# A decoder layer over eight batches: the last pass without its next head, and a reordered end program

**Trace summary.** How to read it: one execution, slowest core, us unless ns; L and a number is a source line. 1 busy time by engine, 2 the same in 40 slices (tenths; PEclk the granted TensorE clock), 3 DMA queues, 4 the chain that set the end, 5 groups by cost and what they waited for, 6 DMA issues and landing times. The chain is left out here.

```text
span 1670.6 us, 16717 instructions
## 1 busy us (share of the span) xinstructions
PE 1375.8 (82%) x5672; PEld 825.9 (49%) x5672; DVE 1311.5 (79%) x1455; ACT 1006.1 (60%) x1576; POOL 874.3 (52%) x432
## 2 busy tenths in 40 slices
PE   5665787787899789897899789897899789888787
PEld 3444444454456445464456445564456445563354
DVE  3999688776988898878988898878988898873335
ACT  5543656547665676747765676748765676744522
POOL 0666266644766366644766266645766366640100
PEclk8776878797999899997999899998999899998998
DMA  6632532306322443306332342306332442300000
GB/s 232 227 126 101 180 126 101 112 30 230 122 103 76 145 161 101 110 31 229 126 113 75 144 160 100 108 31 230 133 105 75 138 167 100 111 28 0 13 0 26
DMA packets 64875, 188.97 MB, mean 113 GB/s; under 512 B 6304, under 2 KB 22560, under 8 KB 64832
## 3 DMA queue, kind: packets, MB, share of 16 engines
q1 hardware_dynamic: 64832, 188.43, 32.6%
HBM read 183.62 MB, written 4.78 MB: 113 GB/s over the span
## 5 line engine op out<-in xcount | busy, mean ns | idle before, releaser
L507 POOL TENSOR_TENSOR reg_a<-reg_a,cb 128x1024 f32<-128x1024 f32 (+1 forms) x256 | 608.3, 2383 | 337.0 <-DVE reg_a L1429 336.5
L1429 DVE TENSOR_TENSOR_SCAN reg_a<-reg_a,pb 128x1024 f32<-128x1024 f32 x256 | 585.0, 2285 | 31.4 <-ACT reg_a L1165 18.0
L1165 ACT ACTIVATE reg_a<-dt,neg_a 128x511 f32<-128x511 f32 x512 | 335.9, 712 | 53.3 <-DVE reg_a L1429 52.8
L802 PE MATMUL py<-ident,reg_a 128*128 128x128 f32 x1984 | 289.8, 296 | 81.7 <-POOL reg_a L507 81.3
L802 PEld LDWEIGHTS py<-ident,reg_a 128*128 128x128 f32 x1984 | 250.9, 154 | 170.3 <-POOL reg_a L507 108.8
L1420 DVE TENSOR_TENSOR pb<-bb,pb 128x1024 f32<-128x1024 f32 x256 | 314.3, 1228 | 21.0 <-DVE reg_a L1429 1.8
L472 POOL TENSOR_TENSOR xs<-xs,hT 128x1024 f32<-128x1024 f32 x24 | 56.7, 2362 | 126.9 <-ACT xs L1083 126.9
L655 PE MATMUL px<-hT,whh 128*128 128x512 f32 x252 | 121.3, 608 | 0.0
L767 PE MATMUL pc<-x2T,w_fc 128*128 128x512 f32 x192 | 100.8, 651 | 14.7 <-ACT reg_m L1090 10.8
L775 PE MATMUL pc<-w_pr,reg_m 128*128 128x256 f32 x384 | 91.5, 384 | 8.6 <-ACT reg_m L1092 8.6
L1075 ACT ACTIVATE xs<-px,half_b 128x512 f32<-128x512 f32 x63 | 41.1, 686 | 80.5 <-PE px L660 67.6
(11 more groups left out here) (269 smaller groups left out, 2430.9 us busy)
## 6 DMA issues: line engine op xcount, KB each, us to landing
bb<-bc_rows SPq DMA_DIRECT2D x256, 512.0 KB, 3.6
cb<-bc_rows SPq DMA_DIRECT2D x64, 512.0 KB, 6.4
xin<-x_in SPq DMA_DIRECT2D x9, 512.0 KB, 3.4
xs<-x_in SPq DMA_DIRECT2D x8, 512.0 KB, 3.3
x_out<-reg_m SPq DMA_DIRECT2D x5, 512.0 KB, 3.5
w_in<-w_inT_in SPq DMA_DIRECT2D x1, 1024.0 KB, 8.2
w_fc<-w_fcT_in SPq DMA_DIRECT2D x1, 1024.0 KB, 10.9
w_pr<-w_prT_in SPq DMA_DIRECT2D x1, 1024.0 KB, 13.1
```

The costliest lines, as they stand in the source:

```text
L507: pool.tensor_tensor(h[:, g % HR, 0:n], h[:, g % HR, 0:n], cb[:, 2 * q:2 * q + n], ALU.mult).then_inc(s["hc_done"], 1)
L802: mm = pe.matmul(py[:, cols_], h[:, g % HR, j, cols_], ident[:], is_transpose=True, start=(q == 0 and j == 0 and i2 == 0), stop=(q == PAIR ...
L1165: ins = act.activation(d_a[:, g % DR, j, 1:], dt[:, c, 1:], ACT.Exp, scale=neg_a[:, c * NS + n + j:c * NS + n + j + 1])
L1429: dve.tensor_tensor_scan(h2[:, g % HR], d_a2[:, g % DR], pb[:, 1:3, :].rearrange("p a t -> p (a t)"), 0.0, ALU.mult, ALU.add).then_inc(s[" ...
```

**Starting point.**

| | us |
|---|---|
| median of 3 runs | 1673.68 |
| lowest, highest | 1673.11, 1678.13 |
| profiled execution: own time | 1672.55 |
| profiled execution: span | 1670.6 |

**Computes.**

```python
x = _layernorm(x + _L0_attn_ref(x, ...))              # mamba: selective scan, 512 channels x 16 states
x = _layernorm(x + _L0_xattn_ref(x, ctx_1024, ...))   # 3 rounds of slot attention and a GRU
x = _layernorm(x + _L0_ffn_ref(x, W_fc, W_proj))      # squared relu FFN, counted into spikes

# one round of slot attention
q_proj = rmsnorm(slots, slot_norm_w) @ Wq.T
scores = jnp.einsum('bkd,bmd->bkm', q_proj, k_proj) * SCALE
attn = jax.nn.softmax(scores, axis=-2)
attn = attn / (jnp.sum(attn, axis=-1, keepdims=True) + EPS)
slots = gru_cell(jnp.einsum('bkm,bmd->bkd', attn, v_proj), slots, gru_wih, gru_whh, gru_bih, gru_bhh)

# the FFN
h = jnp.square(jax.nn.relu(jnp.einsum('bsd,fd->bsf', x, W_fc)))
y = jnp.einsum('bsf,df->bsd', h, W_proj)              # then 5 steps of a spiking neuron, averaged
```

**Modification.** Pass 7 leaves the loop and is written out with `last=True`. There, every step of the next head is left out: the load of the next input, its statistics and norm, the transposes, u projection, convolution, SiLU, x projection, the row store and its wait in the end program. In the end program the context steps come first and all products of batch 6's FFN stand between or behind the rounds instead of inside them; the four gates get a PSUM bank each; VectorE, not GpSimd, multiplies z by the old state (`held`); the table of ScalarE for logarithm and exponential is loaded before the engines meet. Two things change for all passes: the `keep` step writes z first, signals it, and then makes 1 - z from it; and the head of batch 0 starts all four channel groups before its SiLUs. The warm-up of TensorE has 28 products instead of 36.

```diff
-        WARM = 36
+        WARM = 28
...
+        gate_last = (px[:, 1, :], pb[:, 3, :], pb[:, 0, :], pb[:, 1, :])
-        cand_last = (pb[:, 2, :], g_banks[2])
+        cand_last = (pb[:, 2, :], px[:, 0, :])
...
-            with eng.Fori(3, BATCH) as i:
+            with eng.Fori(3, BATCH - 1) as i:
                 body(i, True, True, True, True)
+            body(BATCH - 1, True, True, True, True, last=True)
...
+        NEXT_STEPS = ("next_stats", "next_shift", "next_norm", "turn", "u", "conv", "silu", "xp")
...
+                if last and kind in NEXT_STEPS:
+                    continue
...  TensorE, pass
                         if chunk_end(g) == DT - 1:
-                            pe.wait_ge(s["conv_step"], 2 * (KC - 1))
+                            if last:
+                                pe.wait_ge(s["n_ready"], ET * NI)
+                                pe.wait_ge(s["ypost_done"], DT - 1)
+                                pe.wait_ge(s["unit_read"], reads_before_slot(SLOTS))
+                            else:
+                                pe.wait_ge(s["conv_step"], 2 * (KC - 1))
...  TensorE, end program
-                def third(k, fill):
+                def third(k):
 
                     norms(k)
                     gate_h(k, 0)
                     gate_h(k, 1)
-                    if k:
-                        fill[0]()
                     colsum(k)
+                    gate_h(k, 2)
+                    spread(k)
+                    gate_h(k, 3)
+                    pe.wait_ge(s["an_done"], k + 1)
+                    for j in range(4):
+                        gate_x(k, j)
                     cand_h(k, 0)
-                    spread(k)
-                    fill[1]()
-                    pe.wait_ge(s["an_done"], k + 1)
-                    gate_x(k, 0)
-                    gate_x(k, 1)
-                    gate_h(k, 2)
-                    gate_x(k, 2)
                     cand_h(k, 1)
-                    gate_h(k, 3)
-                    gate_x(k, 3)
                     cand_x(k, 0)
                     cand_x(k, 1)
-                    fill[2]()
...
+                slot_step("ctx", 2)
+                slot_step("ctx", 3)
                 pe.wait_ge(s["x2T_ready"], ET)
+                third(0)
                 up(0, 0)
-                slot_step("ctx", 2)
                 up(0, 1)
-                slot_step("ctx", 3)
-                third(0, (lambda: None, lambda: None, lambda: (up(0, 2), up(0, 3))))
-                third(1, (lambda: (up(0, 4), up(0, 5)), lambda: None, lambda: (up(0, 6), up(0, 7))))
-                third(2, (lambda: down(0, 0), lambda: down(0, 1), lambda: (down(0, 2), down(0, 3))))
+                third(1)
+                up(0, 2)
+                up(0, 3)
+                third(2)
+                up(0, 4)
+                up(0, 5)
                 pe.wait_ge(s["q_h"], ET * NI)
...  the transposes of hT
+                up(0, 6)
+                up(0, 7)
+                down(0, 0)
                 pe.wait_ge(s["x2_norm"], TT)
...  the transposes of x2
+                for i2 in range(1, TT):
+                    down(0, i2)
                 for f in range(FT):
                     up(1, f)
...  ScalarE
                 elif step == "keep":
                     act.wait_ge(s["trz_ready"], 4 * k + 4)
-                    act.activation(one_z, tz, ACT.Copy, scale=-0.5, bias=0.5)
-                    act.activation(tz, tz, ACT.Copy, scale=0.5, bias=0.5).then_inc(s["z_ready"], 2)
+                    act.activation(tz, tz, ACT.Copy, scale=0.5, bias=0.5).then_inc(s["z_ready"], 1)
+                    act.wait_ge(s["z_ready"], 2 * k + 1)
+                    act.activation(one_z, tz, ACT.Copy, scale=-1.0, bias=1.0).then_inc(s["z_ready"], 1)
...
                 if mamba:
-                    keep_bc()
+                    if not last:
+                        keep_bc()
+                    act.preload_act_table_set(LN_EXP)
                 meet(act, i + 2)
...  ScalarE, end program
-                act.preload_act_table_set(LN_EXP)
+                slot_step("ctx", 0)
                 slot_step("load")
-                slot_step("ctx", 0)
+                slot_step("ctx", 1)
...
-                relu(0, 0)
...
-                    if k:
-                        act.preload_act_table_set(LN_EXP)
-                        squares(k)
...
-                    relu(0, *((), (4, 5), ())[k])
+                    if k:
+                        relu(0, 2 * k - 1)
+                        norm_out(0, k - 1)
...
-                    relu(0, *((2, 3), (6, 7), ())[k])
-                    if k < 2:
-                        norm_out(0, k)
+                    if k < NI - 1:
+                        act.preload_act_table_set(LN_EXP)
+                    relu(0, 2 * k)
+                    if k < NI - 1:
+                        squares(k + 1)
+                relu(0, 5, 6, 7)
...  GpSimd, end program
-                slot_step("keep", 0)
                 rstd_last(0, 1)
-                slot_step("keep", 1)
-                slot_step("keep", 2)
...  VectorE, end program
+                def held(k):
+
+                    dve.wait_ge(s["z_ready"], 2 * k + 1)
+                    for j in range(ET):
+                        at = slice(j * L, (j + 1) * L)
+                        dve.tensor_tensor(zh[:, at], tz[:, at], hT[:, j], ALU.mult).then_inc(s["zh_done"], 1)
+                    dve.wait_ge(s["z_ready"], 2 * k + 2)
+                    dve.wait_ge(s["zh_done"], ET * (k + 1))
...
-                third(1, (lambda: (hidden(0, 2), hidden(0, 3)), lambda: stats_out(0, 1), lambda: (shift_out(0, 1), hidden(0, 4), hidden(0, 5)), lambda: None))
-                third(2, (lambda: (hidden(0, 6), hidden(0, 7)), lambda: None, lambda: None, lambda: None))
+                third(1, (lambda: hidden(0, 0), lambda: None, lambda: (hidden(0, 1), stats_out(0, 1)), lambda: shift_out(0, 1)))
+                third(2, (lambda: hidden(0, 2), lambda: None, lambda: hidden(0, 3), lambda: None))
+                hidden(0, 4)
...
                 norm_stats("x2", x2_last[2])
+                for f in (5, 6, 7):
+                    hidden(0, f)
                 norm_apply("x2", x2_last[2], x2_last[2])
```

More of the change, by code:

```diff
@@ L355, in chunks_back, with take @@
             return sum(chunk_end(position) is not None for position in range(g + 1))
-        def take(engine, position, slot_step, mamba, slots, ffn, spikes):
+        def take(engine, position, slot_step, mamba, slots, ffn, spikes, last):
             for step in plan.get((engine, position), ()):
                 kind = step[0]
+                if last and kind in NEXT_STEPS:
+                    continue
                 if (spikes if kind in SPIKE_STEPS else ffn if kind in FFN_STEPS else mamba if kind in MAMBA_STEPS else slots):
@@ L364, in take @@
                     else:
-                        slot_step(*step, spikes=spikes, ffn=ffn, mamba=mamba, slots=slots)
+                        slot_step(*step, spikes=spikes, ffn=ffn, mamba=mamba, slots=slots, last=last)
         @block.sync
@@ L395, in store_out, with body @@
                 sp_.dma_start(tokens(out, i - 3), acc.rearrange("p (i e) -> p i e", e=E)).then_inc(s["out_store"], 16)
-            def body(i, mamba, slots, ffn, spikes):
+            def body(i, mamba, slots, ffn, spikes, last=False):
                 waits = []
@@ L401, in body @@
                     sp_.sem_clear(s["bc_out"])
-                    sp_.dma_start(xin[:], tokens(x, (i + 1) % BATCH)).then_inc(s["xin_load"], 16)
-                    waits += ["xin_load", "ctx_load"]
+                    if not last:
+                        sp_.dma_start(xin[:], tokens(x, i + 1)).then_inc(s["xin_load"], 16)
+                        waits += ["xin_load"]
+                    waits += ["ctx_load"]
                     for g in range(GROUPS):
@@ L427, in body @@
                     waits += ["xres_load"]
-                    keep_rows()
+                    if not last:
+                        keep_rows()
                 for w in waits:
@@ L436, in drain @@
             def drain():
-                sp_.wait_ge(s["bc_out"], 32)
                 for r, b in enumerate(range(BATCH - 3, BATCH)):
@@ L464, in _, with slot_step @@
             meet(pool, 1)
-            def slot_step(step, k=0, j=0, back=0, ffn=False, spikes=False, mamba=False, slots=False):
+            def slot_step(step, k=0, j=0, back=0, ffn=False, spikes=False, mamba=False, slots=False, last=False):
                 if (step, k) == ("ctx", 0):
@@ L492, in step_size, with body @@
                 pool.tensor_tensor(dt[:, c], dt[:, c], sp[:, c], ALU.add).then_inc(s["dt_ready"], 1)
-            def body(i, mamba, slots, ffn, spikes):
+            def body(i, mamba, slots, ffn, spikes, last=False):
                 def filler(position):
-                    take("pool", position, slot_step, mamba, slots, ffn, spikes)
```

(54 more changed lines are left out.)

**Outcome.** Run time went down by 2.4%.

| | before | after |
|---|---|---|
| median, us | 1673.39 | 1633.96 |
| lowest, highest, us | 1670.27, 1678.13 | 1631.40, 1637.04 |
| profiled execution: own time, us | 1672.55 | 1632.3 |
| profiled execution: span, us | 1670.6 | 1630.5 |

The ratio of after to before is 0.9763, with a 95% interval of 0.9732 to 0.9793: faster by 39.7 us by the ratio, 39.4 us by the medians.

What follows compares the result with a forecast made beforehand. The last pass was taken as bounded by VectorE's scans, its tail by TensorE's queue, the end program as a chain mostly through TensorE. Terms of 32.5 us less 3 us left 29.5 us off 1673.7 us: 1644 us, between 1634 and 1654.

Steps and rivals of the forecast that it cites:

- The terms of the end program: End program: first round 7.5 us earlier after the start, three rounds 27.5 us shorter, 9 us given back behind them.
- The first round: End program: with two feed-forward products moved behind it and the context scaled first, it starts 7.5 us earlier after the start.
- The rounds: End program: own gate banks, no down product inside and no GpSimd product beside VectorE make them 23, 23 and 25 us.
- the sum: Whole kernel: 2 + 4.5 + 7.5 + 27.5 - 9 = 32.5 us saved, before 3 us are taken off for waits.
- Moved products: Behind the third round: ups 6 and 7 and four downs now stand there and give 9 us back.
- The shortened last pass: Last pass without the next head: tail 4.5 us shorter, and an estimated 2 us off the middle.
- The 3 us taken off for unseen waits: Rounds, chains over four engines: 3 us less gain for waits that can't be seen, leaving 29.5 us off.
- The slower side: Keep-step split lengthens 21 rounds by 1.5 us each and TensorE stays slow through the rounds: 1680 us; slower by over 0.3%: 0.02.
- The update on VectorE: Rounds of the end program: without a GpSimd product beside VectorE, its 2.30 us update should take 0.7 us.
- 2 us of clock: Last eight ups of the end program: 2 us of slow clock seen at their first, set against their 11 us delay.

**Why the prediction was wrong, and what of it held.**

Predicted were 1644 us, between 1634 and 1654; measured were 1633.96 us, 0.04 us under the range. The direction was right, the size 10 us too small.

**The main cause is the new end program.** Put alone into the kernel before, it took 24.9 us off (ratio 0.9851, 0.9834 to 0.9868), of 39.7 us in all. Of the 24.4 us that it lost in the trace, 17.1 us are idle time of TensorE (34.6 to 17.5 us) and 7.3 us are the same 422 products at a granted clock of 0.95 in place of 0.90. About half hangs on the PSUM banks and the order of the gates: with shared banks and the old order put back, the kernel took 1647.69 against 1633.96 us, and its rounds 27.2 against 23.1 us. The rest, the feed-forward products moved out of the rounds and the context scaled first, was not put alone.

**The terms of the end program held.** The first round was to start 7.5 us earlier behind the start of the end program: it was 5.7 us (11.7 against 17.4 us), the term that was furthest off. The rounds were to take 23, 23 and 25 us: they took 23.1, 23.1 and 24.1 us, 28.2 us saved against 27.5 us in the sum (27.3 us by its own numbers). Moved products were to give 9 us back: the stretch behind the sum on VectorE grew from 50.2 to 59.6 us, 9.4 us. In sum 26 us were forecast and 24.4 us are in the trace.

**The shortened last pass held, in its surroundings.** Forecast were 4.5 us in its tail and 2 us in the middle, 6.5 us in all; pass 7 went from 187.7 to 180.9 us. With only this part of the change left out, pass 7 took 188.7 us; 3.1 us of that difference stand at the last scan and the rest, 4.7 us, in the tail, and the kernel gained 30.2 in place of 39.7 us. But put alone into the kernel before it moved the time by 0.5 us, within its interval, though pass 7 was 7.4 us shorter: the end program behind it ran at a clock of 0.88 in place of 0.90 and took 3.5 us longer, and pass 0 took 2.5 us more. Why the granted clock was lower there was not shown.

**The step that failed is the sum: it had no term for the start of the program, and none on the faster side for the new keep step.** The kernel with the new end program and the shortened last pass, the two parts that the sum did count, took 1644.26 us, 31.3 us off (26.8 to 36.0) where 29.5 us were forecast for the whole. With the start and the keep step added it was 39.7 us: 8.4 us more by the ratios, and 10.5 us by the medians of one chip (1644.26 against 1633.75 us; the second kernel is the whole change with GpSimd's product back, equal to it in time). The traces before and after agree: 3.6 us of the gain lie in the start and pass 0, and 5.0 us in passes 1 to 6, where the forecast had nothing. These 8.6 us and about 1.7 us of a deduction that was too large (below) make up the 10 us that the size was off.

The start alone took 4.4 us off (2.8 to 5.9). The diff has fewer warm-up products, and ScalarE takes up the u projections of all four channel groups ahead of the SiLUs. Before, the warm-up still ran when the first transposes could have begun: they began at 11.24 us, and ScalarE's norm that they read was done at 9.69 us; after, they begin at 10.65 us. And ScalarE took up the third projection at 22.27 us, behind the first SiLUs; after, it does so at 18.63 us.

The keep step writes z first. Alone it took 1.0 us off, within its interval of no effect (2.7 off to 0.8 on). But in each of the five traces with the new step passes 2 to 6 took 938.0 to 938.5 us, and in each of the five without it 941.9 to 946.5 us: 942.3 us before, 938.1 us with the step alone, TensorE busy for 817.5 and 810.8 us with the same products. Whether the earlier signal itself or only the higher clock shortens these passes stays open, and so does why the timed runs of the step alone show so little. The four parts alone add up to 30.8 us. The gap to 39.7 us lies in both pairs: end program and last pass give 31.3 us together and 25.4 us as a sum, start and keep step 8.4 us on top of them and 5.4 us as a sum.

**The 3 us taken off for unseen waits were about 1.7 us too many.** The deduction had no row behind it. The two counted parts were 32.5 us in the sum and are 24.4 + 6.8 = 31.2 us in the trace, so the shortfall was 1.3 us, and the largest piece of it is the start of the first round (5.7 in place of 7.5 us), not waits inside the rounds. That the forecast's 1644 us is the time of the kernel with these two parts alone is in part luck: that kernel was compared with a before of 1675.28 us.

**The slower side did not come.** Splitting the keep step was feared to lengthen 21 rounds by 1.5 us each; alone it took 1.0 us off, within its interval of no effect. TensorE at its slower clock through the rounds did not come either: in rounds 1 and 2 the granted clock was 1.00.

**One part of the rounds' gain was worth nothing by itself.** The update on VectorE was to fall from 2.30 to 0.7 us because GpSimd no longer worked beside it, and it is 0.69 us. In the new order this is not what shortens the rounds: with the product of z and the old state back on GpSimd, and all else as in the change, the kernel took 1633.75 us and its rounds 23.1 us again. There VectorE waited 1.78 us for GpSimd and then needed 0.69 us, so the two did not run side by side, and two up products on TensorE covered the later update. The reading of the 2.30 us stands: in the trace before the first half of the update ran beside GpSimd's product of 2.35 us and ended 0.55 us behind it (1581.50 against 1580.95), and the second half, after it, took 0.69 us. The Trainium skill, Trainium Architecture — The Big Picture, section "What this means for kernel authors", says that VectorE and GpSimd share a port pair under an exclusive lock; these rows agree.

**What to carry to other kernels.**

A long chain over several engines can be counted from rows, product by product: three rounds were forecast at 71 us and took 70.3 us. The forecast missed by the parts of the diff that had no term (8.6 us in the trace), so give each hunk a term, if only "0 by this row". In a recurrent round, put what feeds the longest chain of another engine first on TensorE, and work that nobody waits for at the round's end, where it covers the update; a bank more is worth it if it allows that order (27.2 against 23.1 us a round here). When a part that shortens its own stretch of the trace by 7 us shows nothing in the timed runs, compare the granted clock of the stretches that it did not touch before calling it worthless.

**What the runs showed of the hardware.**

A stretch with unchanged instructions changed its length through TensorE's clock: the old end program took 165.9 us at a granted clock of 0.90 and 169.4 us at 0.88. Behind 3.6 us of idle time on TensorE the first products of a round ran at half speed: 1.06 us each against 0.59 us in the rounds without such a wait, the lower of the two levels, 1.2 against 2.4 GHz. From the timeline of the kernel with the shortened last pass alone:

```profile
1580.86 1.11 PE L882 MATMUL px<-hT,gT 128*64 128x512 f32 x1 [3.61 <-ACT xs L1227]
...
1581.77 1.06 PE L882 MATMUL px<-hT,gT 128*64 128x512 f32 x1
1581.77 1.06 PE L883 MATMUL px<-xs,ones 128*64 128x512 f32 x1
```

In the kernel before, the wait was also 3.61 us and the first products of the same round took 0.64 and 0.59 us, and the slower ones (0.84, then 1.06 us) came 0.9 to 1.5 us later. So the same wait cost the higher clock at once in one trace and a little later in the other. By the Trainium skill, TensorE: Matmul & The Clock Gate, section "Part 1: The HAM clock gate (the "warmup" mystery)", the array's default state is throttled and activity releases the throttle: the rows above agree in so far as the lower level came behind the idle time. The new end program, with half the idle time, held 0.95 in each of the five profiled kernels that had it with gate banks of their own, against 0.90 before. The forecast counted 2 us of clock, at the first up products; the trace has 7.3 us.
